# TensorE loads the next tile's expert number in the middle of the second product and keeps it in registers

## The chip, the cores and the metric
The kernel runs on one core of a Trainium2 chip. The metric is the device time of one execution in microseconds; three timed runs of the kernel before are shown, with their median. A profile was taken of a further execution.

## What is computed
One layer of a perceiver block on 2048 tokens of 256 features (64 sequences of 32), in four parts that follow one another: attention of 16 heads over a context of 257 rows, a recurrent mix along each sequence (RWKV) with its own feed-forward part, and a mixture of 8 experts, of which each token takes two. The last part is the one that matters here:

```
gate = softmax(flat_x @ w_gate.T);  scores, idx = top_k(gate, 2)
cw = (one_hot(idx, 8) * scores[..., None]).sum(1)
h = gelu(einsum('td,edh->teh', x, W1) + b1);  y = einsum('teh,ehd->ted', h, W2) + b2
out = x + einsum('ted,te->td', y, cw)
```

## The kernel before
Products run in 16-bit halves: each operand is a high and a low part, and a product is three passes (high by high, high by low, low by high). In the expert stage each token's row is written twice to a table in device memory, sorted by expert, and the table is worked off in 23 tiles of 256 rows. A tile belongs to one expert. Which one is known only on the chip: VectorE computes a small table, `table[0]` the expert of each tile, `table[1]` its first row, `table[2]` how many experts' weights must be ready. Tiles go through experts 7 down to 0. GpSimd prepares the weights of one expert after the other meanwhile (L331 to L333).

Each engine runs its own instruction stream over the tiles (`expert_tiles`, L1013): tiles 0 and 1 written out, a loop of 10 turns with two tiles each (index i, the two tiles differ in `par`), and tile 22 written out. For tile j, TensorE's `step` (L1292) does this in order:
- `transposes` of tile j + 1 (L1272, 4 instructions), after a wait for the rows' load;
- `value_load` of the tile's expert and ready count (L1296, L1297): its sequencer reads two numbers from the table into registers and checks their bounds;
- waits for the tile's low halves and the first weights (L1298, L1299);
- the first product (L1307, 48 matmuls of 256 columns); the weights' address depends on the expert, so the sequencer issues address instructions between the matmuls;
- `outputs` of tile j - 1 (L1278): the same two numbers loaded for that tile (L1279, L1280), waits for VectorE's low halves of the hidden values (L1250), for the second weights and for a free output bank (L1281 to L1284), then the second product (L1288), in two halves u of 24 matmuls.

ScalarE takes the high part of the transposed rows (L1124), the gelu (L1146) and its high part (L1137); VectorE the low parts (L1204, L1250) and the output with its bias (L1241). SyncE stores a tile's output rows (L1039), loads a bias (L1043) and the rows of a later tile (L1035), in this order within a tile.

When the tiles of the first seven experts are stored (L1094, tiles 0 to 16 here), GpSimd gathers each token's first result row (L1088, 16 gathers), multiplies and adds (L1102, L1104), then gathers the second rows (16 gathers), which VectorE adds (L1261); SyncE writes the result (L1073).

Of the kernel before, what the change touches and what calls it, by code (L numbers as in the profile page):

```python
# [19 lines left out]
FF, NE = 1024, 8  # L20
# [23 lines left out]
NTILE = (2 * TOK + NE * (RT - 1)) // RT  # L44
# [37 lines left out]
def perceiver_layer(nc, x, ctx_t, ctx_last, w_all, w_value2, vecs, bo, route_consts, w1, b1, w2, b2, out):  # L82
    stack = ExitStack()
    with stack:
# [12 lines left out]
        def place(name, off, shape, dt=F32):  # L97

            n = 1
            for s in shape:  # L100
                n *= s
            size = n * (2 if dt == F16 else 4)
            size = (size + 31) // 32 * 32
            assert off % 4 == 0 and off + size <= ARENA * 4, (name, off, size)
            flat = arena[:, off // 4:(off + size) // 4]
            if dt != F32:
                flat = flat.bitcast(dt)
            flat = flat[:, 0:n]
            at[name] = off + size
            if len(shape) == 1:  # L110
                return flat
            names = " ".join(f"d{i}" for i in range(len(shape)))
            return flat.rearrange(f"p ({names}) -> p {names}", **{f"d{i}": s for i, s in enumerate(shape)})
# [867 lines left out]
        table = place("table", at["first_f"], [3, NTILE], I32)  # L981
# [31 lines left out]
        def expert_tiles(eng, step, trail=None, per=0):  # L1013

            step(0, 0, 0)
            step(1, 0, 1)
            with eng.Fori(1, NTILE // 2) as i:
                if trail:
                    trail.enter(i - 1, per)
                for par in range(2):  # L1020
                    step(i * 2 + par, i, par)
            if trail:
                trail.leave(NTILE // 2 - 1)
            step(NTILE - 1, NTILE // 2, 0)

        def last_tile(j):
            return isinstance(j, int) and j == NTILE - 1
# [236 lines left out]
        def moe_tensor(pe):  # L1264
            te = nc.tensor
            pe.wait_ge(table_ready, 1)

            def transposes(j, i, par):
                pe.wait_ge(xg_in[par], i * 16 + 16)
                for k in range(KC):  # L1270
                    for u in range(2):
                        ins = te.transpose(PS[:, 7 * par, RT * k + P * u:RT * k + P * (u + 1)], xg[:, par, u, P * k:P * (k + 1)], ident)  # L1272
                ins.then_inc(t_ps, 1)

            def weights(e, part, at_col, n):
                return experts[:, bass.ds(e, 1), at_col:at_col + n].rearrange("p e n -> p (e n)")

            def outputs(j, par):  # L1278
                e = pe.value_load(table[0:1, 0, bass.ds(j, 1)], min_val=0, max_val=NE - 1)  # L1279
                ready = pe.value_load(table[0:1, 2, bass.ds(j, 1)], min_val=1, max_val=NE)  # L1280
                pe.wait_ge(g_lo, j * 2 + 2)  # L1281
                pe.wait_ge(w2_ready, ready)
                if not (isinstance(j, int) and j < 2):
                    pe.wait_ge(y_out, j - 1)  # L1284
                for u in range(2):
                    for m in range(3 * FC):
                        f, (a, b) = m // 3, PASSES[m % 3]
                        ins = te.matmul(PS[:, 5 + par, D * u:D * (u + 1)], hid16[:, par, f, a, P * u:P * (u + 1)],  # L1288
                                        weights(e, b, W2_AT + (2 * f + b) * D, D), start=m == 0, stop=m == 3 * FC - 1)
                ins.then_inc(y_ps, 1)  # L1290

            def step(j, i, par):  # L1292
                first = isinstance(j, int) and j == 0
                if not last_tile(j) and not first:
                    transposes(j + 1, i + par, 1 - par)
                e = pe.value_load(table[0:1, 0, bass.ds(j, 1)], min_val=0, max_val=NE - 1)  # L1296
                ready = pe.value_load(table[0:1, 2, bass.ds(j, 1)], min_val=1, max_val=NE)  # L1297
                pe.wait_ge(x_lo_out, j + 1)  # L1298
                pe.wait_ge(w1_ready, ready)  # L1299
                for f in range(FC):  # L1300
                    if first and f == FC // 2:
                        transposes(1, 0, 1)
                    if f % 2 == 0 and not first:
                        pe.wait_ge(gel_out, j * FC + (f + 2 - FC))
                    for m in range(3 * KC):
                        k, (a, b) = m // 3, PASSES[m % 3]
                        ins = te.matmul(PS[:, 1 + f // 2, RT * (f % 2):RT * (f % 2 + 1)], weights(e, a, (2 * k + a) * FF + P * f, P),  # L1307
                                        x16[:, par, k, b], start=m == 0, stop=m == 3 * KC - 1)
                    ins.then_inc(hid_ps, 1)
                if not (isinstance(j, int) and j == 0):  # L1310
                    outputs(j - 1, 1 - par)

            transposes(0, 0, 0)
            expert_tiles(pe, step)
            outputs(NTILE - 1, (NTILE - 1) % 2)

        def after_attention_sync(sp):

# [21 lines left out]
        def after_attention_tensor(pe):  # L1340
            rwkv_tensor(pe)
            moe_tensor(pe)
# [567 lines left out]
```

## Time and profile before

| | us |
|---|---|
| timed runs | 1143.01, 1144.63, 1144.61 |
| median | 1144.61 |
| the profiled execution, its time | 1143.1 |
| its span, first to last instruction | 1141.3 |
| first L1288 / last L1241 in it | 868.77 / 1124.65 |

Engines are named PE (TensorE), PEld (its weight loads), DVE (VectorE), ACT (ScalarE), POOL (GpSimd) and SP (SyncE); a q behind the name marks an instruction of the engine's sequencer, which is not counted as busy. Times of the trace are microseconds from the first instruction. In a timeline, equal instructions in a row are merged into one line with their count; a matmul's listed duration holds its passage through the array, so the last of a group ends some 0.16 us after the next could start. "Idle before" names what released the engine; "issue" means nothing that the profile shows.

### The profile page before, as it was taken

The numbers are of one execution on the slowest core, as the hardware profiler recorded it, in microseconds if no ns is written. First come the engines' busy times: TensorE is split into PE (matmuls) and PEld (weight loads), VectorE is DVE, ScalarE is ACT, GpSimd is POOL, SyncE is SP. The second block draws the span as 40 slices with busy tenths as digits, with TensorE's granted clock in tenths as the row PEclk, the third lists the DMA queues.
The fourth block names the chain that finished last, engine by engine and source line by source line (L and its number), as shares of the span: only waits on it lengthen the run. The fifth ranks groups of instructions, "written<-read, shape, count | busy, mean of one in ns | idle before, by whom it ended". The sixth has DMA issues, their size and how long they took to land.

```text
span 1141.3 us, 27538 instructions
## 1 busy us (share of the span) xinstructions
PE 952.1 (83%) x9069; PEld 717.1 (63%) x9070; DVE 711.0 (62%) x1433; ACT 555.4 (49%) x1186; POOL 738.8 (65%) x1032
## 2 busy tenths in 40 slices
PE   4655899999999999996758897884629999999994
PEld 3344677777777777775334555453428888888883
DVE  6423577777777777775669585955456557553343
ACT  0332466666666666664336463544306454545541
POOL 8489766666666666675237374667669999920495
PEclk9887799999999999998879898887959999999997
DMA  8001133322222232291000000210124555412325
GB/s 298 0 19 52 40 95 91 89 78 85 81 78 78 80 86 78 78 263 42 1 1 1 1 1 1 74 38 5 70 89 133 164 170 156 143 46 62 99 76 168
DMA packets 96411, 91.58 MB, mean 80 GB/s; under 512 B 4593, under 2 KB 89713, under 8 KB 96113
## 3 DMA queue, kind: packets, MB, share of 16 engines
q1 hardware_dynamic: 51824, 46.98, 13.7%
q0 software_dynamic: 7424, 25.17, 6.7%
q10 hardware_dynamic: 37120, 18.88, 6.0%
q8 instruction: 25, 0.41, 0.1%
q14 instruction: 18, 0.14, 0.0%
HBM read 53.79 MB, written 37.22 MB: 80 GB/s over the span
## 4 chain that ended last, share of the span: by engine, by line
PE 62%; POOL 14%; DVE 11%; issue 6%; ACT 5%; DMA 1%; POOLq 0%; DVEq 0%; SPq 0%; ACTq 0%
PE PS L1307 9%; PE PS L803 9%; PE PS L1288 8%; PE PS L1771 6%; PE PS L1800 6%; PE PS L1788 6%; PE PS L1761 5%; PE PS L1815 4%; POOL arena L1088 3%; POOL arena L315 2%; PE PS L901 2%; PE PS L1819 1%; DVE arena L1685 1%; PE PS L820 1%; PE PS L1729 1%
## 5 line engine op out<-in xcount | busy, mean ns | idle before, releaser
L1564 ACT ACTIVATE arena<-PS 128x640 f16<-128x640 f32 x128 | 90.1, 704 | 184.5 <-PE PS L1819 184.5
L803 PE MATMUL PS<-arena 128*128 128x512 f16 (+1 forms) x768 | 150.2, 358 | 16.9 <-POOL arena L315 8.8
L1250 DVE TENSOR_TENSOR arena<-arena 128x1024 f16<-128x1024 f32 x46 | 101.9, 2232 | 95.7 <-ACT arena L1137 95.7
L1666 DVE SCALAR_TENSOR_TENSOR arena<-PS,arena 128x640 f16<-128x640 f32 x128 | 105.4, 824 | 75.0 <-ACT arena L1564 75.0
L1288 PE MATMUL PS<-arena 128*128 x1104 | 124.6, 273 | 10.9 <-issue 10.9
L803 PEld LDWEIGHTS PS<-arena 128*128 128x128 f16 x768 | 78.4, 103 | 83.0 <-POOL arena L315 9.8
L1307 PE MATMUL PS<-arena 128*128 128x256 f16 x1104 | 127.0, 276 | 1.9 <-DVE arena L1204 1.6
L315 POOL TENSOR_TENSOR arena<-arena 128x512 f16<-128x512 f32 (+1 forms) x64 | 85.5, 1353 | 60.2 <-ACT arena L515 28.6
L1288 PEld LDWEIGHTS PS<-arena 128*128 128x128 f16 x1104 | 105.8, 98 | 29.7 <-issue 16.9
L1695 DVE TENSOR_REDUCE arena<-PS 128x2 f32<-128x514 f32 x128 | 88.7, 693 | 55.8 <-PE PS L1788 55.8
L1307 PEld LDWEIGHTS PS<-arena 128*128 x1104 | 106.9, 99 | 18.4 <-issue 4.0
L1771 PE MATMUL PS<-arena 128*128 128x256 f16 x768 | 107.6, 278 | 6.8 <-DVE arena L1653 6.8
L1761 PE MATMUL PS<-arena 128*128 128x257 f16 x768 | 109.6, 279 | 1.4 <-ACT arena L1543 1.4
L1589 ACT ACTIVATE arena<-PS,arena 128x257 f32<-128x257 f32 x256 | 107.0, 474 | 1.2 <-DVE arena L1695 1.1
L1800 PEld LDWEIGHTS PS<-arena 128*128 128x128 f16 x2304 | 77.6, 98 | 47.3 <-issue 46.2
L1788 PE MATMUL PS<-arena 64*128 64x257 f32 x512 | 91.8, 436 | 9.6 <-POOL arena L1453 9.1
L1146 ACT ACTIVATE arena<-PS,arena 128x256 f32<-128x256 f32 x184 | 76.9, 472 | 42.0 <-PE PS L1307 40.2
L1800 PE MATMUL PS<-arena 128*128 128x65 f16 x2304 | 92.6, 194 | 3.5 <-issue 1.7
L1465 POOL TENSOR_SCALAR arena<-arena 128x128 f16<-128x128 f32 x128 | 38.1, 298 | 88.5 <-DVE arena L1676 86.5
L1771 PEld LDWEIGHTS PS<-arena 128*128 128x128 f16 x768 | 74.9, 99 | 21.9 <-DVE arena L1653 11.3
L1815 PE MATMUL PS<-arena 128*128 128x128 f32 x512 | 83.7, 287 | 0.0
L1761 PEld LDWEIGHTS PS<-arena 128*128 128x128 f16 x768 | 75.0, 99 | 13.1 <-ACT arena L1543 1.9
(237 smaller groups left out, 1836.9 us busy)
## 6 DMA issues: line engine op xcount, KB each, us to landing
routed<-arena ACTq DMA_DIRECT2D x16, 1152.0 KB, 6.1
arena<-in_ctx_t SPq DMA_DIRECT2D x64, 257.0 KB, 2.8
arena<-in_w POOLq DMA_DIRECT2D x16, 1024.0 KB, 6.0
returned<-arena SPq DMA_DIRECT2D x1, 5888.0 KB, 27.3
arena<-routed SPq DMA_DIRECT2D x23, 256.0 KB, 2.8
returned<-arena SPq DMA_DIRECT2D x23, 256.0 KB, 2.2
arena<-in_b SPq DMA_DIRECT2D x23, 128.0 KB, 3.1
arena<-in_w_all SPq DMA_DIRECT2D x1, 2312.0 KB, 12.6
```

The lines of the kernel that those rows point to most:

```text
L315: return g.tensor_tensor(out, a, b, ALU.subtract)
L803: ins = te.matmul(out, lhs(a), rhs(b), start=n == 0, stop=n == last)
L1250: v.tensor_tensor(hid16[:, par, f, LO], gel[:, f], hid16[:, par, f, HI], ALU.subtract).then_inc(g_lo, 1)
L1288: ins = te.matmul(PS[:, 5 + par, D * u:D * (u + 1)], hid16[:, par, f, a, P * u:P * (u + 1)], weights(e, b, W2_AT + (2 * f + b) * D, D), st ...
L1307: ins = te.matmul(PS[:, 1 + f // 2, RT * (f % 2):RT * (f % 2 + 1)], weights(e, a, (2 * k + a) * FF + P * f, P), x16[:, par, k, b], start=m ...
L1589: ins = s.activation(Pr[:, j, h], PS[:, 2 * j + h, 0:SK], ACT.Exp, bias=nm[:, j, h:h + 1])
L1666: v.scalar_tensor_tensor(PT[:, LO], PS[:, 6:8].rearrange("p a n -> p (a n)")[:, 0:5 * P], P_SCALE, PT[:, HI], ALU.mult, ALU.subtract).then ...
L1761: ins = te.matmul(PS[:, 4, 0:SK], W16[:, k, a, WK + P * j:WK + P * (j + 1)], ctx16[:, par, k, b, 0:SK], start=m == 0, stop=m == 5)
L1771: ins = te.matmul(PS[:, 5, 0:D], ctx16[:, par, k, a, P * j:P * (j + 1)], W16[:, k, b, WV:WV + D], start=m == 0, stop=m == 5)
L1788: ins = te.matmul(PS[:, 2 * j + h, 0:SK], Qbd[heads, b // 2, j, b % 2], Kt[heads, b % 2, j, 0:SK], start=True, stop=True)
L1800: ins = te.matmul(PS[:, 2 * (1 - j), OUT0 + 65 * h:OUT0 + 65 * (h + 1)], lhs, rhs, start=m == 0, stop=m == len(terms) - 1)
L1815: te.transpose(PS[:, 6, P * (2 * h + k):P * (2 * h + k + 1)], Pr[:, j, h, P * k:P * (k + 1)], ident)
```

## The change
The two numbers of a tile are loaded once. `expert_of(j)` makes the two loads; `outputs` calls it for tile j + 1 between its two halves and returns the values; `step` gets the values of its tile and of the tile before as arguments. Across the loop's turns they are kept in four registers: `carry` writes them at a turn's end, `carried` reads them at its beginning. In the first tile, which has no second product, the next tile's values are loaded after the first product.

```diff
-            def outputs(j, par):
-                e = pe.value_load(table[0:1, 0, bass.ds(j, 1)], min_val=0, max_val=NE - 1)
-                ready = pe.value_load(table[0:1, 2, bass.ds(j, 1)], min_val=1, max_val=NE)
+            kept = [pe.alloc_register(n) for n in ("this_expert", "this_ready", "last_expert", "last_ready")]
+
+            def expert_of(j):
+                return (pe.value_load(table[0:1, 0, bass.ds(j, 1)], min_val=0, max_val=NE - 1),
+                        pe.value_load(table[0:1, 2, bass.ds(j, 1)], min_val=1, max_val=NE))
+
+            def outputs(j, par, expert, fetched=None):
+                e, ready = expert
                 pe.wait_ge(g_lo, j * 2 + 2)
                 pe.wait_ge(w2_ready, ready)
                 if not (isinstance(j, int) and j < 2):
                     pe.wait_ge(y_out, j - 1)
+                following = None
                 for u in range(2):
+                    if u and fetched is not None:
+                        following = expert_of(fetched)
                     for m in range(3 * FC):
...
                 ins.then_inc(y_ps, 1)
-
-            def step(j, i, par):
+                return following
+
+            def step(j, i, par, expert, e_last):
+                e, ready = expert
                 first = isinstance(j, int) and j == 0
                 if not last_tile(j) and not first:
                     transposes(j + 1, i + par, 1 - par)
-                e = pe.value_load(table[0:1, 0, bass.ds(j, 1)], min_val=0, max_val=NE - 1)
-                ready = pe.value_load(table[0:1, 2, bass.ds(j, 1)], min_val=1, max_val=NE)
                 pe.wait_ge(x_lo_out, j + 1)
                 pe.wait_ge(w1_ready, ready)
...
-                if not (isinstance(j, int) and j == 0):
-                    outputs(j - 1, 1 - par)
-
+                if first:
+                    return expert_of(1)
+                return outputs(j - 1, 1 - par, e_last, None if last_tile(j) else j + 1)
+
+            def carry(e, e_last):
+                for register, value in zip(kept, (*e, *e_last)):
+                    pe.reg_mov(register, value)
+
+            def carried():
+                this_e, this_ready, last_e, last_ready = kept
+                return [(pe.snap(e, min_val=0, max_val=NE - 1), pe.snap(ready, min_val=1, max_val=NE))
+                        for e, ready in ((this_e, this_ready), (last_e, last_ready))]
+
+            e0 = expert_of(0)
             transposes(0, 0, 0)
-            expert_tiles(pe, step)
-            outputs(NTILE - 1, (NTILE - 1) % 2)
+            e1 = step(0, 0, 0, e0, None)
+            carry(step(1, 0, 1, e1, e0), e1)
+            with pe.Fori(1, NTILE // 2) as i:
+                e, e_last = carried()
+                e_next = step(i * 2, i, 0, e, e_last)
+                carry(step(i * 2 + 1, i, 1, e_next, e), e_next)
+            e, e_last = carried()
+            step(NTILE - 1, NTILE // 2, 0, e, e_last)
+            outputs(NTILE - 1, (NTILE - 1) % 2, e)
```

## Rows read from the trace of the kernel before
**Rows 1.** The page: span, a group of matmuls, a DMA issue with its landing time
```profile
span 1141.3 us, 27538 instructions
...
L1288 PE MATMUL PS<-arena 128*128 x1104 | 124.6, 273 | 10.9 <-issue 10.9
...
arena<-routed SPq DMA_DIRECT2D x23, 256.0 KB, 2.8
```
**Rows 2.** Busy time and granted clock (PEclk) in a stretch of the expert stage
```profile
core 0: us, PE busy (x) PEld busy (x) DVE busy (x) ACT busy (x) POOL busy (x), PEclk, DMA share, GB/s
928.00:951.00 23.00, 22.36 (x200) 19.28 (x200) 17.92 (x8) 11.15 (x22) 21.92 (x10) 1.00 0.52 175
```
**Rows 3.** Timeline of PE: start, duration, line, operation, count [idle before]
```profile
868.77 5.43 PE L1288 MATMUL PS<-arena 128*128 x48
...
945.07 0.60 PE L1272 MATMUL PS<-arena 128*128 128x128 f32 x4
945.60 5.41 PE L1307 MATMUL PS<-arena 128*128 128x256 f16 x48
951.71 5.43 PE L1288 MATMUL PS<-arena 128*128 x48 [0.70 <-issue]
956.98 0.60 PE L1272 MATMUL PS<-arena 128*128 128x128 f32 x4
957.43 5.41 PE L1307 MATMUL PS<-arena 128*128 128x256 f16 x48
963.18 5.43 PE L1288 MATMUL PS<-arena 128*128 x48 [0.34 <-issue]
...
1056.61 5.43 PE L1288 MATMUL PS<-arena 128*128 x48 [0.34 <-issue]
```
**Rows 4.** Single lines of one tile: count, ns min/median/max, first and last start
```profile
L1307 PE MATMUL PS<-arena x48: 272/273/281, 945.6 to 950.7; 128*128 128x256 f16 x48
L1307 PEldq FUSED_REGOPS  x32: 46/46/60, 945.5 to 949.6; - x32
...
L1279 PEldq FUSED_REGOPS  x2: 46/98/151, 949.8 to 950.2; - x2
L1279 PEldq TENSOR_LOAD <-arena x1: 309/309/309, 949.9 to 949.9; - x1
...
L1280 PEldq SEQ_ASSERT  x1: 18/18/18, 951.2 to 951.2; - x1
...
L1288 PEldq FUSED_REGOPS  x16: 46/46/60, 951.6 to 953.5; - x16
...
L1296 PEldq FUSED_REGOPS  x2: 46/98/151, 955.5 to 955.9; - x2
```
**Rows 5.** The chain of waits behind tile 16: start, duration, what
```profile
1062.25 0.70 DVE arena L1241
...
1063.11 2.19 DMA returned<-arena
...
1066.83 1.07 POOL arena L1088
```
**Rows 6.** Timeline of POOL: the second and the last of 32 gathers
```profile
1068.21 1.94 POOL L1088 DMA_INDIRECT arena<-returned,arena  x1 [0.30 <-issue]
...
1132.13 0.95 POOL L1088 DMA_INDIRECT arena<-returned,arena  x1 [0.30 <-issue]
```
**Rows 7.** Timeline of DVE: two low halves, outputs, the last addition
```profile
939.58 8.13 DVE L1250 TENSOR_TENSOR arena<-arena 128x1024 f16<-128x1024 f32 x2 [2.99 <-ACT arena L1137]
947.63 0.68 DVE L1241 SCALAR_TENSOR_TENSOR arena<-PS,arena 128x512 f32<-128x512 f32 x1
...
1124.65 0.69 DVE L1241 SCALAR_TENSOR_TENSOR arena<-PS,arena 128x512 f32<-128x512 f32 x1 [4.55 <-PE PS L1288]
...
1136.30 1.67 DVE L1261 SCALAR_TENSOR_TENSOR arena<-arena 128x256 f32<-128x256 f32 x4 [5.41 <-DMA arena<-returned,arena]
```
**Rows 8.** Timeline of SP: the load of a later tile's rows
```profile
951.27 0.38 SPq L1035 DMA_DIRECT2D arena<-routed  x1
```

## The prediction
> **What bounds the kernel now.** I read the page first: the span is 1141.3 us, and of TensorE's lines L1288, the second expert product, carries 10.9 us of idle time whose releaser is "issue" [rows 1]. "Issue" means that the engine waited for nothing another engine did. Then the granted clock and busy times of a steady stretch of the expert stage: the clock is 1.00, so full speed, TensorE is busy 22.36 of 23 us, and the next busiest engine there, GpSimd, works ahead on expert weights [rows 2]. So in this stage TensorE's own order sets the pace, and the question is where it is not fed.
>
> The timeline of TensorE shows the pattern [rows 3]. A tile is 48 products of L1307, 48 of L1288 and 4 transposes of L1272. From 951.71 (L1288) to 956.98 (L1272) are 5.27 us for 48 products, so one starts every 0.109 us. L1272 to L1307 takes 0.45 us, which is what four such steps take. But L1307 to L1288 takes 6.11 us (945.60 to 951.71) or 5.75 us (957.43 to 963.18), and 48 steps need only 5.25. That is 0.86 and 0.50 us of idle, alternating between the two tiles of a loop turn. The transposes of the other tile show a small one too: 945.07 to 945.60 is 0.53.
>
> Why it idles is in the sequencer's rows of one tile [rows 4]. The sequencer hands out products ahead of the engine; I call the distance its lead. In L1307 it issues its 32 address instructions from 945.5 to 949.6, while the products run from 945.6 to 950.7: 4.3 us against 5.25, so the lead grows from nothing to about 1.0 us. Then come the two table loads with their bounds checks, 949.8 to 951.2 (1.5 us with the spacing to the next instruction), then the waits, and the first address instruction of L1288 stands at 951.6. The engine ran out at 950.85 and got its next product at 951.71. The loads for the first product are better hidden: at 955.5, when they begin, L1288 has started (955.5 - 951.71) / 0.109 = 35 of its 48 products, so 13 and the 4 transposes are still ahead of the engine, 17 in all, and that work ends at 957.42. This lead of 1.9 us just covers the loads and waits up to 957.43. I take 1.9 us as the most that the lead can reach, since L1288's second half has no address instructions at all (its 16 all lie before 953.5) and the sequencer still got no farther.
>
> **What the end hangs on.** The chain of waits runs from L1288 of tile 16 (1056.61) over VectorE's L1241 and a store to the returned rows (2.19 us) to GpSimd's first gather at 1066.83 [rows 5]. From there GpSimd works without a gap that TensorE sets: 16 gathers, the first addition, 16 gathers, the last at 1132.13, 65.3 us later, and VectorE adds the last chunk at 1136.30 [rows 6, 7]. TensorE's own last output (L1241 at 1124.65) is 11.65 us ahead of that. So what counts is how much earlier tile 16 ends. What is saved in tiles 17 to 22 only adds slack.
>
> **The change, part by part.**
> Removed: the two loads between L1307 and L1288 and the two between L1272 and L1307, about 1.5 us of sequencer time each pair. Added: one pair in the middle of L1288; register moves that carry four values at the loop's end, and their reading at its head. Unchanged: every product, transposes, semaphore waits and their order, all DMAs. Nothing moves past another queue: the loads are TensorE's own and feed only TensorE; SyncE and ScalarE keep their own.
>
> What the removed pairs cost now is the excess over the engine's own pace. From L1288 of tile 0 (868.77) to that of tile 16 (1056.61) are 187.84 us for 16 tiles, 11.74 each [rows 3]. The pace without idle is 5.27 + 0.44 + 5.25 = 10.96. So at most 16 x 0.78 = 12.5 us can be won before tile 16 ends.
>
> What the added pair costs follows from the lead in a tile after the change. At the end of L1288 it is 1.9 us, as today. The transposes' and the first product's waits take 957.43 - 956.98, some 0.4 us, so L1307 starts with 1.5; it gains 1.0 in L1307, up to the limit of 1.9. The waits ahead of L1288 (951.2 to 951.71, without loads) cost 0.5: 1.4 left. The first half of L1288 is handed out in 2.0 us (951.6 to 953.5 and one step) while 24 products run 2.6: plus 0.6, so 1.9 again. The loads then take 1.5 and 0.1 for the next product to arrive: 0.3 us of lead remain and the engine doesn't notice. The second half needs no address instructions and fills the lead up again. The cover is thus the queued products; where it is gone the whole 1.6 us show, once per tile.
>
> The loop's moves and reads don't stand in the trace of before. The low end is a few instructions of 0.05 us, spaced 0.1 as the address instructions are: 0.2 to 0.4 us of lead, hidden. Below nothing I exclude, since nothing else goes away. The high end is that each of the four values is bounds-checked anew, as behind a load: of a pair's 1.5 us, the two loads proper are 0.6 [rows 4], so two checks with their spacing are 0.9 and four 1.8. With 1.8 gone at the loop's head, the first tile of a turn is down to 0.1, gets 0.4 from the transposes and loses 0.4 in the waits; 0.1 + 1.0 - 0.5 + 0.6 = 1.2 at the middle of L1288, and it idles 0.4 us there, 0.5 with the turn's own branch: 8 turns, 4 us given back. I take the low end, since these values come from a register that was checked when it was loaded and a move is nearest to the plain address instructions; 0.03 us a tile, 0.5 us, I leave for starts of a phase.
>
> Behind the first gather, 32 gathers take 0.95 us, but a few near 1.9, as the one at 1068.21 beside VectorE's work [rows 6]. Which ones collide will shift, so 65.3 us may become 64 to 67. I keep 65.3.
>
> **Sum.** 12.5 - 0.5 = 12.0 us. The profiled execution took 1143.1 us (span 1141.3 and 1.8 around it), and gives 1131.1. The three timed runs are 1143.01, 1144.63 and 1144.61, median 1.5 above the profiled one; I predict 1131.5, between the two bases.
>
> One rule of the Trainium skill would undo this. The trace shows 17 products ahead, 34 instructions with their weight loads [rows 4]. The page "TensorE: Matmul & The Clock Gate", section "Architectural detail: the array is 16× 32×32, not 1× 128×128", gives TensorE a queue 64 deep; by that the lead could be 32 products, an estimate of 3.5 us, all four loads would be hidden already, the idle would have another cause and the result would be rival 4's. The trace does not agree: the lead stops at 17 and the engine idles right behind the loads.
>
> **The rivals.**
> 1. The carried values cost more (checks at the loop's head), or the second half of L1288 computes its 16 addresses anew because the values of the first are not kept across the loads. The latter alone costs the half 2.0 us of issue for 2.6 of work and leaves 0.9 at its end, which still suffices; with the checks it leaves the turn's first tile 1 us short, some 1.2 us of idle in all: 4 to 9.6 us given back, 1135 to 1140.5. For it: nothing in the trace shows such code. Against: today the second half reuses the first's addresses [rows 4].
> 2. VectorE becomes late. While GpSimd splits weights, the two L1250 of a tile take up to 8.13 us together; L1241 follows at 947.63, and SyncE's load of a later tile behind it goes out at 951.27 and lands some 2.8 us later, 2.9 us ahead of the transposes at 956.98 that need it [rows 1, 3, 7, 8]. Two tiles at the new pace shorten that by 1.6, to 1.3. If the L1250 pair grows to 10 us, some 10 tiles lose up to 0.5 us: 1134 to 1137.
> 3. Slower: the stall only moves into L1288. Today the lead at the middle of L1288 is 24 - (953.6 - 951.71) / 0.109, some 6 products or 0.65 us; loads of 1.6 there would leave 0.95 us of idle per tile in place of 0.78, 16 x 0.17 = 2.7 us: 1145.8 on the profiled base, 1147 on the median. It decides where the lead at the start of L1288 stays under 1.6 - 0.78 - 0.6 = 0.2 us. With the loads ahead of it gone, even a first product that starts with no lead ends with 1.0 - 0.5 = 0.5, so it takes a wait ahead of L1288 that really ends last. Against it: the L1250 pair ends at 947.7, 4 us ahead of 951.71.
> 4. No effect: the loads are hidden already and the idle has another cause, or GpSimd's chain gives all back: 1143 to 1145. Against it: the idle follows the loads in each tile.
>
> **How the numbers follow.** Forecast 0.73 (1129.5 to 1134); rival 1 0.11; rival 2 0.07; rival 3 0.05; rival 4 0.04. The range runs from 1129, which is the whole 12.5 with 1.5 us from the gathers, to 1137, which takes in rival 2 and half of rival 1; it leaves out some 0.15. A change under 0.2%, 2.3 us, can't be told from none in this kernel. Faster 0.91, same 0.05 (rival 4 and a little of 3), slower 0.04.
>
> **What would show it.** Right: L1288 follows L1307 by 5.25 us in every tile; starts of L1288 16 tiles apart by 175 to 177 us; the loads stand behind the 16th address instruction with no hole in L1288; the first gather some 12 us earlier, near 1055; gathers and additions as long as now. Wrong: a hole of 0.3 to 1 us after product 24 of L1288 (rival 3, or 1 where only the loop's first tile has it); more than 16 address instructions in L1288 (rival 1); TensorE idle with VectorE or a DMA as releaser (rival 2); the first gather earlier but the last not (rival 4). What would make the number wrong most easily is a lead that is smaller than I read it: 0.3 us is all that remains behind the loads.

## The result and the profile after

The changed kernel takes 1128.29 us (median of 4 runs, 1127.51 to 1128.45) against 1143.81 for the kernel before (1142.81 to 1144.63): a ratio of 0.9862, 95% interval 0.9848 to 0.9876, some 15.5 us faster. Forecast were 1131.5 and a range down to 1129.0. The direction came as predicted, and so did the mechanism in the expert stage; the size was too small by 3.2 us, and the time lies 0.7 us outside the range.

First the page of the changed kernel: the span, and the second product (now L1296), which answers to the second line of [rows 1]. The columns are busy us, mean ns of one, and idle time of the engine ahead of them with its releaser.

```profile
span 1125.7 us, 27381 instructions
...
L1296 PE MATMUL PS<-arena 128*128 x1104 | 124.3, 273 | 0.1
```

10.9 us of idle time have become 0.1. Then TensorE's timeline of the changed kernel, against [rows 3]; L1315 is the first product now.

```profile
868.41 5.72 PE L1296 MATMUL PS<-arena 128*128 x48
...
939.47 0.60 PE L1272 MATMUL PS<-arena 128*128 128x128 f32 x4
939.91 5.40 PE L1315 MATMUL PS<-arena 128*128 128x256 f16 x48
945.15 5.40 PE L1296 MATMUL PS<-arena 128*128 x48
950.39 0.60 PE L1272 MATMUL PS<-arena 128*128 128x128 f32 x4
950.82 5.41 PE L1315 MATMUL PS<-arena 128*128 128x256 f16 x48
...
1043.40 5.40 PE L1296 MATMUL PS<-arena 128*128 x48
```

The second product follows the first by 5.24 us (939.91 to 945.15), where it was 6.11 or 5.75, and there is no hole in it: 945.15 to 950.39 are 48 steps of 0.109. From tile 0 to tile 16 (868.41 to 1043.40) are 174.99 us, 10.94 a tile; from one steady tile to the next it is 10.92. Tile 0 is the exception: its second product takes 5.72 us in place of 5.40. The lead has not built up there yet, and the loads leave a hole of 0.32 us in its middle.

The single lines of this tile, in the view of [rows 4], show where the loads have gone.

```profile
L1315 PEldq FUSED_REGOPS  x23: 46/46/46, 939.9 to 943.1; - x23
...
L1315 PEldq FUSED_REGOPS  x8: 46/46/46, 940.0 to 941.0; - x8
...
L1315 PEldq FUSED_REGOPS  x7: 46/46/46, 942.1 to 943.1; - x7
...
L1296 PEldq FUSED_REGOPS  x5: 46/46/46, 945.0 to 945.6; - x5
...
L1281 PEldq FUSED_REGOPS  x2: 46/107/168, 945.8 to 946.3; - x2
...
L1282 PEldq SEQ_ASSERT  x1: 18/18/18, 947.3 to 947.3; - x1
...
L1324 PEldq FUSED_REGOPS  x1: 138/138/138, 959.4 to 959.4; - x1
...
L1335 PEldq COMPARE_BRANCH  x1: 208/208/208, 959.6 to 959.6; - x1
L1335 PEldq FUSED_REGOPS  x1: 155/155/155, 959.8 to 959.8; - x1
```

The sequencer issues the last address of the first product at 943.1, 1.9 us before the last of these products starts (945.0). That this lead has a limit shows too: eight addresses were issued in the us from 940.0, but from 942.1 to 943.1 their starts are 0.16 us apart, which with two addresses per three products is TensorE's own pace. The sequencer is through with those of the second at 945.6, 0.45 us after that product began, and begins the loads at 945.8. The first half's 24 products keep TensorE busy until 945.15 + 24 x 0.1092 = 947.77; the loads are over by 947.4. So 0.4 us of lead remain, where the prediction had 0.3. The carried values cost 0.14 us (L1324) at a turn's end and 0.155 us with the loop's own counter at its head, with no checks: the low end.

Last, the end of the kernel: GpSimd's gathers (against [rows 5, 6]) and VectorE's last output and last two additions (against [rows 7]).

```profile
1053.60 1.07 POOL L1088 DMA_INDIRECT arena<-returned,arena  x1 [44.16 <-issue]
...
1117.81 0.95 POOL L1088 DMA_INDIRECT arena<-returned,arena  x1 [0.30 <-issue]
```
```profile
1108.22 0.69 DVE L1241 SCALAR_TENSOR_TENSOR arena<-PS,arena 128x512 f32<-128x512 f32 x1 [4.55 <-PE PS L1296]
1108.83 3.25 DVE L1261 SCALAR_TENSOR_TENSOR arena<-arena 128x256 f32<-128x256 f32 x8
1117.38 1.68 DVE L1261 SCALAR_TENSOR_TENSOR arena<-arena 128x256 f32<-128x256 f32 x4 [5.30 <-DMA arena<-returned,arena]
1120.68 1.67 DVE L1261 SCALAR_TENSOR_TENSOR arena<-arena 128x256 f32<-128x256 f32 x4 [1.61 <-DMA arena<-returned,arena]
```

With these the 15.6 us between the two spans can be laid out, each term a difference of two rows:

| stretch | before | after | difference |
|---|---|---|---|
| start to the second product of tile 0 | 868.77 | 868.41 | -0.36 |
| from there to that of tile 16 | 187.84 | 174.99 | -12.85 |
| to GpSimd's first gather | 10.22 | 10.20 | -0.02 |
| first to last gather | 65.30 | 64.21 | -1.09 |
| last gather to VectorE's last addition | 4.17 | 2.87 | -1.30 |
| to the end of the span | 5.00 | 5.02 | +0.02 |

The first term is no work of the change: over all profiles taken, tile 0's second product starts between 867.3 and 870.7, a spread of 3.4 us, and runs of the kernel before on one chip differ by as much (1141.79 to 1145.33). The second is the term that the prediction was about. The two ahead of the last line, 2.4 us together, lie in a stretch to which the prediction's sum gave nothing. The experiments take the two questions in turn: is the lead what hides the loads, and what shortened the end.

### The profile page after: what moved, and what is told of

Its sections match the earlier page's. It is cut to its first block, busy times and chain, and to the rows that moved or that the text cites. A ratio compares the mean times of both kernels' runs of the same rounds, so it can differ in the third digit from the quotient of the medians.

```text
span 1125.7 us, 27381 instructions
## 1 busy us (share of the span) xinstructions
PE 947.0 (84%) x9069; PEld 720.0 (64%) x9070; DVE 715.1 (64%) x1433; ACT 554.6 (49%) x1186; POOL 742.9 (66%) x1032
## 4 chain that ended last, share of the span: by engine, by line
PE 65%; DVE 12%; POOL 11%; ACT 5%; issue 5%; DMA 1%; POOLq 0%; DVEq 0%; SPq 0%; ACTq 0%
PE PS L1315 10%; PE PS L1296 9%; PE PS L803 9%; PE PS L1797 6%; PE PS L1826 6%; PE PS L1814 6%; PE PS L1787 5%; PE PS L1841 4%; POOL arena L315 2%; PE PS L901 2%; PE PS L1845 1%; DVE arena L1711 1%; PE PS L820 1%; PE PS L1755 1%; ACT arena L1590 1%
## 5 line engine op out<-in xcount | busy, mean ns | idle before, releaser
L1250 DVE TENSOR_TENSOR arena<-arena 128x1024 f16<-128x1024 f32 x46 | 107.3, 2352 | 89.2 <-ACT arena L1137 89.0
L1315 PE MATMUL PS<-arena 128*128 128x256 f16 x1104 | 126.9, 276 | 1.6 <-DVE arena L1204 1.6
L1296 PE MATMUL PS<-arena 128*128 x1104 | 124.3, 273 | 0.1
L1315 PEld LDWEIGHTS PS<-arena 128*128 x1104 | 108.9, 99 | 15.5 <-issue 2.0
L1296 PEld LDWEIGHTS PS<-arena 128*128 128x128 f16 x1104 | 107.7, 98 | 13.1 <-issue 0.4
```

Source lines behind the costliest of these rows:

```text
L1250: v.tensor_tensor(hid16[:, par, f, LO], gel[:, f], hid16[:, par, f, HI], ALU.subtract).then_inc(g_lo, 1)
```

## Experiments on the lead

The changed kernel ran once more beside the first three, as their base.

> The changed kernel once more, on the chip of the next three, as their base. Expected: 15 to 16 us under the kernel before; a tile of 10.92 us with no idle ahead of, in or behind the second product; the last gather's landing short (about 2.8 us) and the landing of the third chunk's gathers long (about 4.5 us from the last one's issue).

Measured: 1128.56 us (1128.26 to 1128.70), 15.1 under the 1143.62 of the kernel before on that chip. Tiles 0 to 16 took 174.96 us, and the last gather to the last addition 1121.90 - 1118.88 = 3.02; the third chunk (four of the second 16 gathers make a chunk) landed 4.75 us behind its last gather (1113.88 to 1118.63). It repeats.

**One part alone.** The loads stay ahead of the first product; the second takes the values of the tile before from registers.

```diff
                 if not last_tile(j) and not first:
                     transposes(j + 1, i + par, 1 - par)
+                e, ready = expert = expert_of(j)
                 pe.wait_ge(x_lo_out, j + 1)
...
-                return outputs(j - 1, 1 - par, e_last, None if last_tile(j) else j + 1)
+                    outputs(j - 1, 1 - par, e_last)
+                return expert
...
```

> One part of the change alone: the pair of loads stays ahead of the first product, as in the kernel before, and the second product takes the values of the tile before from registers. Lead theory (the sequencer is up to 17 products, 1.9 us, ahead, and refills that in the second half of the second product): the pair and the waits of 0.4 us just use the lead up, so idle of 0.05 to 0.15 us a tile ahead of the first product, none ahead of the second, and 1 to 2.5 us over the changed kernel. Rival (each pair of loads costs the same 0.4 us wherever it stands): 6 to 7 us over the changed kernel.

Measured: 1130.33 us (1129.16 to 1130.66), 1.8 over the changed kernel of the same chip. TensorE's timeline:

```profile
1030.02 0.60 PE L1272 MATMUL PS<-arena 128*128 128x128 f32 x4
1030.74 5.41 PE L1315 MATMUL PS<-arena 128*128 128x256 f16 x48
1035.99 5.40 PE L1296 MATMUL PS<-arena 128*128 x48
1041.23 0.60 PE L1272 MATMUL PS<-arena 128*128 128x128 f32 x4
1041.68 5.41 PE L1315 MATMUL PS<-arena 128*128 128x256 f16 x48
```

The first product comes 0.72 and 0.45 us behind the transposes, where 0.44 is their own time: 0.28 us of idle in one tile of two, none ahead of the second product. That is the lead theory's size (16 tiles took 177.32 us, 2.4 more) and a third of the rival's. So taking away the pair between the first and the second product is enough for nearly all of the gain.

**The loads doubled.** Two pairs in the middle, of which one number each is used.

```diff
-                        following = expert_of(fetched)
+                        following = expert_of(fetched)[0], expert_of(fetched)[1]
```

> The loads in the middle of the second product are doubled: two pairs, 3.06 us, of which one number each is used. Lead theory: 3.06 plus 0.1 for the next product to arrive, less 1.9 us of queued products, leaves 1.1 to 1.25 us of idle in the middle of each second product; the tile is 12.0 to 12.15 us, tile 16 ends 17.5 to 20 us later than in the changed kernel, and the kernel is some 2 to 5 us slower than the one before. Rival (the loads run beside the products whatever they take): no idle, as the changed kernel. Rival (the queue holds 32 products, 3.5 us): no idle either.

Measured: 1146.15 us (1144.70 to 1147.32), ratio to the kernel before 1.0024, interval 1.0014 to 1.0034. A tile took 11.80 us (879.99 to 891.79) and 16 tiles 189.44, 14.5 more than in the changed kernel, where 17.5 to 20 were expected. The timeline of one tile and the sequencer's loads in it:

```profile
891.79 2.78 PE L1296 MATMUL PS<-arena 128*128 x24
895.28 2.79 PE L1296 MATMUL PS<-arena 128*128 x24 [0.71 <-issue]
```
```profile
L1281 PEldq FUSED_REGOPS  x3: 46/151/151, 892.5 to 894.4; - x3
...
L1282 PEldq SEQ_ASSERT  x2: 18/18/18, 893.9 to 895.2; - x2
```

This is the clearest measure of the lead. The hole is in the very middle, after 24 products. The first half is used up at 891.79 + 24 x 0.1092 = 894.41, the loads run from 892.5 to 895.28, when the next product starts. The lead was 894.41 - 892.5 = 1.9 us, and what the 2.8 us of loads exceed it by, 0.87, is the idle time (the profile's 0.71 counts from the end of the last product's passage). Both rivals, loads beside the products without limit and a queue of 32 products, are out. The idle is under the expected 1.1 because the second pair comes without its two address instructions: 2.8 us of loads, not 3.06. A stall inside the second product, as the third rival of the prediction described it, thus makes a slower kernel; here it takes twice the loads. Compared with the kernel before, 1.6 us of the slowdown lie in the 16 tiles (189.44 against 187.84).

**Another place.** One pair, ahead of the second product's first half.

```diff
-                    if u and fetched is not None:
+                    if not u and fetched is not None:
                         following = expert_of(fetched)
```

> One pair per tile as in the changed kernel, but ahead of the second product's first half in place of its middle, where the kernel before idled. Lead theory: the lead there is now 1.9 us less the waits of 0.3 to 0.5, and the pair takes 1.53, so idle of 0 to 0.2 us a tile and 0 to 3 us over the changed kernel. Rival (the place decides: what stalled there before stalls there again): idle of 0.5 to 0.9 us ahead of each second product, 8 to 14 us over the changed kernel.

Measured: 1129.14 us (1127.97 to 1130.48), the same as the changed kernel within the runs' spread. TensorE's timeline at the start of the stage:

```profile
868.31 5.43 PE L1296 MATMUL PS<-arena 128*128 x48 [0.85 <-issue]
...
885.07 5.40 PE L1315 MATMUL PS<-arena 128*128 128x256 f16 x48
890.31 5.40 PE L1296 MATMUL PS<-arena 128*128 x48
```

At tile 0, where the lead has not built up, the old stall is there with 0.85 us; two tiles later the second product follows the first by 5.24. 16 tiles took 175.11 us, 0.1 more than in the changed kernel. So it is not the middle that makes the loads free, nor is the pair ahead of the second product costly in itself. With one pair per tile in place of two, the lead has built up again when the pair comes. The run before shows the limit of this: ahead of the first product one pair, with the loop's turn and the waits beside it, still idles 0.28 us in every other tile.

## Experiments on the end

The prediction said that what is saved in tiles 17 to 22 "only adds slack", since TensorE's last output stands 11.65 us ahead of VectorE's last addition [rows 7]. But behind that output VectorE's additions of the first two chunks are waiting, and SyncE's stores of the result wait for these additions and for the landing of the last tile's own store. SyncE's timeline of the kernel before shows the first three of the four stores:

```profile
1127.71 1.20 SPq L1073 DMA_DIRECT2D out<-arena  x2
...
1130.92 0.37 SPq L1073 DMA_DIRECT2D out<-arena  x1
```

And that of the changed one:

```profile
1111.23 1.25 SPq L1073 DMA_DIRECT2D out<-arena  x2
...
1119.09 0.37 SPq L1073 DMA_DIRECT2D out<-arena  x1
```

Before, all three went out ahead of the last gather, the first two beside the last four gathers (1127.65 to 1132.13). After, the first two go out 5.7 to 6.6 us ahead of the last gather (1117.81), and the gathers of the third chunk land late (VectorE's addition at 1117.38 waited 5.30 us); the third store follows only behind the last gather. Three runs test whether that is the cause.

**TensorE's end later, nothing else.** In the changed kernel, 32 more products in the last tile, into a free bank.

```diff
+                    if last_tile(j) and not u:
+                        for m in range(32):
+                            te.matmul(PS[:, 1, 0:D], hid16[:, par, 0, 0, 0:P], weights(e, 0, W2_AT, D), start=True, stop=True)
```

> The changed kernel with 32 products more (3.5 us, into a bank that is free by then) in the last tile's second product, so TensorE's end moves later and nothing before it. Collision theory (the result's first two stores go out right behind TensorE's end and slow down the gathers then in flight): the stores go out 3.5 us later, beside the last four gathers, whose landing to VectorE's addition takes 4 to 4.5 us in place of 2.9, and the kernel is 1 to 1.5 us over the changed one. Rival (TensorE's end has 12 us to spare, as the prediction held): no change.

**TensorE's end earlier, nothing else.** In the kernel before, 32 products fewer in the last tile's second product.

```diff
-                    for m in range(3 * FC):
+                    n = 8 if last_tile(j) else 3 * FC
+                    for m in range(n):
...
-                                        weights(e, b, W2_AT + (2 * f + b) * D, D), start=m == 0, stop=m == 3 * FC - 1)
+                                        weights(e, b, W2_AT + (2 * f + b) * D, D), start=m == 0, stop=m == n - 1)
```

> The kernel before with 32 products fewer in the last tile's second product (a tile whose rows nobody reads), so TensorE's end moves 3.5 us earlier and nothing before it. Collision theory: last gather to VectorE's last addition 2.8 to 3.3 us in place of 4.2, and 1 to 1.4 us under the kernel before. Rival (only slack): no change.

**The stores held back.** In the kernel before, SyncE waits for the last gather ahead of its stores.

```diff
+            sp.wait_ge(gather_in[1][NC - 1], CT * 16)
             for c in range(NC):
                 sp.wait_ge(added, c + 1)
```

> The kernel before, with the result's four stores held back until the last gather has landed. Collision theory: the last gather lands without company, 2.8 to 3.0 us to VectorE's addition in place of 4.2; the end itself may be later, since four stores then go out at once. Rival (the landing is long by its own place or by chance): 4.2 us as before.

The last gather and VectorE's last addition in the three, in this order (each first the timeline of GpSimd, then that of VectorE):

```profile
1120.43 0.95 POOL L1088 DMA_INDIRECT arena<-returned,arena  x1 [0.30 <-issue]
```
```profile
1124.73 1.67 DVE L1261 SCALAR_TENSOR_TENSOR arena<-arena 128x256 f32<-128x256 f32 x4 [5.03 <-DMA arena<-returned,arena]
```
```profile
1132.71 0.95 POOL L1088 DMA_INDIRECT arena<-returned,arena  x1 [0.30 <-issue]
```
```profile
1135.59 1.67 DVE L1261 SCALAR_TENSOR_TENSOR arena<-arena 128x256 f32<-128x256 f32 x4 [1.63 <-DMA arena<-returned,arena]
```
```profile
1130.38 0.95 POOL L1089 DMA_INDIRECT arena<-returned,arena  x1 [0.30 <-issue]
```
```profile
1133.21 1.67 DVE L1262 SCALAR_TENSOR_TENSOR arena<-arena 128x256 f32<-128x256 f32 x4 [3.57 <-DMA arena<-returned,arena]
```

From the last gather to the last addition it is 4.30 us with the end moved later in the changed kernel, 2.88 with it moved earlier in the kernel before, 2.83 with the stores held, against 4.17 before and 2.87 after. All three landings came as the collision theory has it, and the rivals (slack, the gather's own place) are out. In all runs with the gathers in this order and no store in the last 4 us ahead of the last gather the landing took 2.8 to 3.3 us; with the doubled loads, where three stores are ahead of it again (from 1129.24), 4.46. Which of the three stores counts most is not shown: where the landing is long, the third is always out too by then, 0.7 to 1.2 us ahead of the last gather.

In time, the later end took the changed kernel to 1130.17 us (1129.68 to 1131.53), 1.6 to 1.9 over its two medians, where 1 to 1.5 were expected. The earlier end took the kernel before to 1141.30 (1140.20 to 1143.18) from 1143.96, ratio 0.9980, interval 0.9971 to 0.9990: about 2.3 us by the ratio, for an instruction stream that TensorE finishes with 12 us to spare. That is 1.0 more than the landing gives. The profile shows where most of it lies. In the kernel before, the 12th and 13th of GpSimd's second 16 gathers were longer than the others; this is GpSimd's timeline there, and that of two gathers at the same time with TensorE's end moved earlier:

```profile
1126.28 1.06 POOL L1088 DMA_INDIRECT arena<-returned,arena  x1 [0.30 <-issue]
1127.65 1.68 POOL L1088 DMA_INDIRECT arena<-returned,arena  x1 [0.30 <-issue]
```
```profile
1126.45 0.96 POOL L1088 DMA_INDIRECT arena<-returned,arena  x1 [0.30 <-issue]
1127.71 0.95 POOL L1088 DMA_INDIRECT arena<-returned,arena  x1 [0.30 <-issue]
```

The 32 gathers with the first additions took 64.46 us in place of 65.30. What made the two gathers longer is not shown. VectorE's additions ran beside them (1125.26 to 1128.51), but with the end moved earlier the gather at 1126.45 also ran beside additions (1126.11 to 1127.78) and took 0.96. With the stores held, one run gave 1143.01 us: the faster landing is given back, since all four stores then go out behind the last gather, and from the last addition to the end of the span it is 8.0 us in place of 5.0. That run shows the landing alone.

**What the chain leaves.** Since GpSimd's chain sets the end, its second 16 gathers were put ahead of its first additions, which don't need them.

```diff
             for c in range(NC):
-                combine(0, c)
-            for c in range(NC):
                 tiles_stored(c + 1)
                 gather(1, c)
+            for c in range(NC):
+                combine(0, c)
```

> The changed kernel with GpSimd's second 16 gathers ahead of its first additions, which need no second gather. If GpSimd's chain alone sets the end, the landing of the last gather (2.9 us) then hides behind the additions: VectorE's last addition right behind GpSimd's last one, 2 to 3 us under the changed kernel. Rival (the second gathers wait for a tile that is not stored yet by then, or something else is next): no gain or slower.

Measured: 1127.17 us (1125.57 to 1128.72), 1.1 to 1.4 under the changed kernel's medians with overlapping runs: ratio to the kernel before 0.9857, interval 0.9842 to 0.9872, where the changed kernel has 0.9862 and 0.9867. A gain of that size is not established by these runs. VectorE's timeline and its single lines, and GpSimd's timeline, show why it isn't the 2 to 3 us expected:

```profile
1108.22 12.15 DVE L1261 SCALAR_TENSOR_TENSOR arena<-arena 128x256 f32<-128x256 f32 x16
```
```profile
L1261 DVE SCALAR_TENSOR_TENSOR arena<-arena x16: 473/693/2555, 1108.2 to 1119.9; 128x256 f32<-128x256 f32 x16
```
```profile
1115.34 2.38 POOL L1104 TENSOR_TENSOR arena<-arena 128x1024 f32<-128x1024 f32 x1
```

The landing is hidden, and GpSimd is through at 1117.72 in place of its last gather's landing at some 1120.6. But VectorE's 16 additions now run beside GpSimd's and take 12.15 us, 0.76 each on average where eight alone took 3.25 (0.41 each). Two of them took 2.56 us, each beside one of GpSimd's additions of 2.38 us. The last four start at about 1118.7, 1 us behind GpSimd's end.

## Why the prediction missed, point by point

- **What bounds the stage** was right: TensorE's idle ahead of the second product came from the loads that its sequencer made there with too little lead. It went when one of the tile's two pairs went, either of them.
- **The lead** was right, and the doubled loads measured it: 1.9 us, some 17 products. So was its course through a steady tile: 1.9 at the first product's end (943.1 against 945.0), and 0.4 us left behind the loads where 0.3 were expected. In tile 0 the lead is shorter, and 0.32 us of idle came in the second product's middle. The Trainium skill ("TensorE: Matmul & The Clock Gate", "Architectural detail: the array is 16× 32×32, not 1× 128×128") gives TensorE a queue depth of 64. A lead of 32 products, which the prediction estimated from it, is not what the runs show: 2.8 us of loads left a hole of 0.87.
- **What the removed pairs cost** was mis-sized by 0.85 us: "at most 12.5", less 0.5 "for starts of a phase", made 12.0, and 12.85 came. The pace without idle was read as 10.96 and is 10.92, so 13.2 us stood to be won, not "at most 12.5". Of the 0.5, only the 0.32 in tile 0 was used.
- **The carried values** came at the end that was taken, 0.14 us plus a share of 0.155, hidden.
- **The step that failed** is "what is saved in tiles 17 to 22 only adds slack". TensorE's last output was off the chain, with 11.65 us to spare, but VectorE's first additions and the first stores of the result wait for it, and these stores ran beside the last gathers, which are on the chain. The change moved TensorE's end from 7.8 us ahead of the last gather's issue (1124.34 to 1132.13, last product's start) to 9.9 us (1107.91 to 1117.81). That took the stores off the last gather: its landing fell from 4.17 to 2.87 us, 1.30 less, shown by moving the end alone in both kernels and by holding the stores alone. The prediction's sum had no term for the last landing, in either direction.
- **GpSimd's 65.3 us**, which were kept though the prediction bounded them by 64 to 67, became 64.21. Of the 1.09 us, 0.99 lie in the first 16 gathers, of which three in place of four were slowed by a VectorE operation (22.59 us from the first to the additions, against 23.58). Why it is three and not four was not tested. The size was inside the bound; the value taken was not the one that came.
- **The rivals**: the slower one (a stall inside the second product) appeared in every tile only when the loads were doubled; VectorE never became late (TensorE did not wait for it after tile 0's start); no address instructions were repeated (16 from 943.5 to 945.6). The range's lower end, 1129, stood on 12.5 us and 1.5 from the gathers, 14.0 together. These two gave 12.85 and 1.09, 13.94 together. The collision's 1.30 came on top, and without it the median would be near 1129.6, inside the range.

## What to carry to other kernels

A sequencer that runs ahead of its engine hides work of its own up to the lead that it has at that place, so read the lead (the last instruction of a group issued against the last one started) ahead of counting loads, and leave the lead room to refill between two pieces of such work. Here the lead came back from 0.4 us behind the loads to 1.9 at the end of the next first product. An engine that ends long before the kernel does is not out of the sum: list what its last instruction releases, and look what these transfers and additions run beside. Where the end is a chain of transfers, give its last landing a term of its own.

## What the runs showed that was not expected

Stores of the result, 512 KB each, issued close ahead of the last gather, lengthened the stretch from that gather's issue to the addition from between 2.8 and 3.3 us to between 4.2 and 4.5. A table load with its check costs TensorE's sequencer 0.7 to 0.8 us, of which the read itself is 0.3. VectorE's additions, 0.41 us apart when alone, took 0.76 us on average beside GpSimd's, the longest 2.56 us. GpSimd's gathers of 0.95 us took up to 1.94 where they began while one of VectorE's low halves ran.
